# Attention output: heads projected from the raw products, scaled by row and summed afterwards

### Which function is being tuned?

```python
# x (2, 1024, 128); 16 heads of 64; one key and value head for all
h = layernorm(x) * (1 + ca) + sa
q = rope(h @ Wq) * 64 ** -0.5;  k, v = split(h @ Wkv);  k = rope(k)
attn = softmax(where(causal, -big, q @ k.T))      # per head
x = x + ga * (concat_heads(attn @ v) @ Wo)        # Wo (1024, 128)
h = layernorm(x) * (1 + cb) + sb
x = x + gb * sum_e(comb[:, e] * (h @ expert_w[e].T + expert_b[e]))   # top 2 of 8
```

### What was edited?

The reciprocals are no longer spread and multiplied into `o_raw`. ScalarE copies the sums to `sums_sb`, `sT` transposes them, and VectorE takes the reciprocals there, one per query row and head (16 columns). `wo` is now one stage per group: it takes the raw products and projects each head by itself, 64 rows deep, into 8 blocks of 128 columns in PSUM. ScalarE reads the 8 blocks, each scaled with its head's reciprocal per row, into `heads_out`; VectorE sums the 8 and adds the result to `x_sb`. `rT`, `picks`, `take`, `wo_more`, `pick_row` and `oT` go. The fixed first and last parts of the order (`EARLY`, `LATE`, written out in the kernel) and the buffers of the last stages (`HOMES`) are listed anew. The lists are left out of the diff; in them `picks` is gone, each `rT` is an `sT`, and each `wo` is two stages, mostly next to one another. The end of `LATE` reads after the change:

```diff
@@ -180,8 +181,9 @@
 
     for p in range(1, PARTS - 1):
         at(before, 2 * p + 2, "sums", p, 0, 2)
-        at(after, 2 * p + 2, "rT", p, 0, 2)
-        at(before, 2 * p + 3, "wo", p)
+        at(after, 2 * p + 2, "sT", p, 0, 2)
+        for g in range(2):
+            at(before, 2 * p + 3, "wo", p, g)
 
     for p in range(3, PARTS):
         jobs = [("max", p, m) for m in range(len(max_jobs(p)))]
@@ -245,14 +247,14 @@
             order.append(("unit", G, i))
             order += jobs[len(jobs) * i // n:len(jobs) * (i + 1) // n]
             if (G, i) == (GROUPS - 1, 3):
-                order.append(("rT", 15, 0, 1))
+                order.append(("sT", 15, 0, 1))
             if i < gaps:
                 order += small[len(small) * i // gaps:len(small) * (i + 1) // gaps]
         order += sorted(before[G], key=rank) + [("pv", G)] + after[G]
-    order += [("norm2", 7), ("sums", 15, 1, 2), ("pv_more", 31, 1), ("norm2T", 7), ("rT", 15, 1, 2), ("pv_more", 31, 2),
+    order += [("norm2", 7), ("sums", 15, 1, 2), ("pv_more", 31, 1), ("norm2T", 7), ("sT", 15, 1, 2), ("pv_more", 31, 2),
               ("router", 7)]
     order += [("top", 7, k) for k in range(TOPS)]
-    order += [("pv_more", 31, 3), ("wo", 15), ("combT", 7), ("take", 15), ("wo_more", 15), ("stats2", 8), ("bias", 7),
+    order += [("pv_more", 31, 3), ("wo", 15, 0), ("combT", 7), ("wo", 15, 1), ("stats2", 8), ("bias", 7),
               ("expert", 6, 1), ("mix", 6, 1, 0, EXPERTS), ("norm2", 8), ("expert", 7, 0), ("norm2T", 8),
               ("mix", 7, 0, 0, 4), ("router", 8), ("expert", 7, 1)]
     order += [("top", 8, k) for k in range(4)]
@@ -265,9 +267,9 @@
 
 
 
-HOMES = {("sums", 15, 1, 2): 2, ("norm2T", 7): 1, ("rT", 15, 1, 2): 2, ("router", 7): 1, ("wo", 15): 1,
-         ("combT", 7): 3, ("bias", 7): 0, ("expert", 6, 1): 2, ("expert", 7, 0): 1, ("norm2T", 8): 2,
-         ("router", 8): 0, ("expert", 7, 1): 3, ("combT", 8): 0, ("bias", 8): 2}
+HOMES = {("sums", 15, 1, 2): 1, ("norm2T", 7): 3, ("sT", 15, 1, 2): 2, ("router", 7): 1, ("wo", 15, 0): 1,
+         ("wo", 15, 1): 2, ("combT", 7): 3, ("bias", 7): 1, ("expert", 6, 1): 0, ("expert", 7, 0): 2,
+         ("norm2T", 8): 1, ("router", 8): 1, ("expert", 7, 1): 3, ("combT", 8): 1, ("bias", 8): 2}
 
 
 PV_PARTS = {GROUPS - 1: (0, 2, 4, 6, 8)}
@@ -278,7 +280,7 @@
 
 
 FILLS = {"mod": 1, "gates": 1, "norm1T": 1, "tab": 1, "kv": 1, "q0": 1, "q": 1, "max": 1, "mT": 1, "pv": 0, "sums": 1,
-         "rT": 1, "wo": 1, "norm2T": 1, "router": 1, "combT": 1, "bias": 1, "expert": 2, "unit": 0}
+         "sT": 1, "wo": 1, "norm2T": 1, "router": 1, "combT": 1, "bias": 1, "expert": 2, "unit": 0}
 BUFFERS = 4
 
 
@@ -309,7 +311,7 @@
 def masks_in_units():
 
     found = {}
-    on_pe = [stage for stage in ORDER if stage[0] in FILLS or stage[0] in ("ones", "pv_more", "wo_more")]
+    on_pe = [stage for stage in ORDER if stage[0] in FILLS or stage[0] in ("ones", "pv_more")]
     for stage, following in zip(on_pe, on_pe[1:]):
         if stage[0] == "max" and following[0] == "unit":
             p, m = stage[1:]
@@ -405,9 +407,10 @@
         P_sum = sb("P_sum", [T, 2, 2, N])
         P_rest = sb("P_rest", [T, N])
         o_raw = sb("o_raw", [2 * DH, 2, PAIRS, T])
-        recips = sb("recips", [T, T])
-        pick_row = sb("pick_row", [T, 4, 2, DH])
-        oT = sb("oT", [2 * DH, 2, PAIRS, T])
+        sums_sb = sb("sums_sb", [T, T])
+        recips = sb("recips", [T, 2, 4, 4])
+        heads_out = sb("heads_out", [T, 2, 8, DIM])
+        heads_sum = sb("heads_sum", [T, 2, DIM])
 
         logits = sb("logits", [T, B, EXPERTS])
         sorted_l = sb("sorted_l", [T, B, 8])
@@ -431,7 +434,8 @@
         loaded = {n: sem(f"loaded_{n}") for n in ("x0", "x1", "c", "mod0", "mod1", "ident", "halves", "wkv", "wq0", "wq1", "wo", "we", "late")}
         rows_loaded = [sem("rows_loaded0"), sem("rows_loaded1")]
         wq_turned, wq_backward = sem("wq_turned"), sem("wq_backward")
-        pick_ready, q_first = sem("pick_ready"), sem("q_first")
+        q_first = sem("q_first")
+        heads_summed, x_added = sem("heads_summed"), sem("x_added")
         consts_ready, ones_ready = sem("consts_ready"), sem("ones_ready")
         half_ready = sem("half_ready")
         masks_ready = sem("masks_ready")
@@ -750,39 +754,26 @@
                                                         P_rest[:, e * BANK + i * T:e * BANK + (i + 1) * T],
                                                         start=False, stop=(i == 3))
                     last.then_inc(filled, 1)
-                elif name == "rT":
-
+                elif name == "sT":
                     _, p, g0, g1 = stage
                     wait_taken(pe, ("sums", p, g0, g1))
-                    if p == 0:
-                        pe.wait_ge(pick_ready, 1)
-                    to, filled = take(stage)
-                    for i in range(4):
-                        for g in range(g0, g1):
-                            rows = slice(g * DH, (g + 1) * DH)
-                            last = nc.tensor.matmul(to[:, g * BANK + i * T:g * BANK + (i + 1) * T],
-                                                    pick_row[rows, i].rearrange("p e d -> p (e d)"), recips[rows, :],
-                                                    start=True, stop=True)
+                    to, filled = take(stage)
+                    nc.tensor.transpose(to[:, 0:T], sums_sb[:], ident_sb[:]).then_inc(filled, 1)
+                elif name == "wo":
+
+                    _, p, g = stage
+                    b = p % 2
+                    if p < 2 and g == 0:
+                        pe.wait_ge(wo_scaled, p + 1)
+                    wait_taken(pe, ("pv", 2 * p + g))
+                    to, filled = take(stage)
+                    for n in range(4):
+                        pair = 4 * g + 2 * (n % 2) + n // 2
+                        for e in range(2):
+                            rows = slice(e * DH, (e + 1) * DH)
+                            last = nc.tensor.matmul(to[:, e * BANK + n * T:e * BANK + (n + 1) * T],
+                                                    o_raw[rows, p % 2, 4 * g + n, :], wo_g[rows, b, pair, :], start=True, stop=True)
                     last.then_inc(filled, 1)
-                elif name in ("wo", "wo_more"):
-                    p = stage[1]
-                    b = p % 2
-                    if p < 2:
-                        pe.wait_ge(wo_scaled, p + 1)
-                    last_part = p == PARTS - 1
-                    to, filled = take(stage) if name == "wo" else (X[AT["wo", p][0]], full[AT["wo", p][0]])
-                    halves = range(2) if not last_part else range(1) if name == "wo" else range(1, 2)
-                    for g in halves:
-                        if last_part:
-                            wait_taken(pe, ("rT", p, g, g + 1))
-                        elif g == 0:
-                            wait_taken(pe, ("rT", p, 0, 2))
-                        for n in range(4 * g, 4 * g + 4):
-                            pair = 4 * g + 2 * (n % 2) + n // 2 % 2
-                            last = nc.tensor.matmul(to[:, 0:DIM], oT[:, p % 2, n, :], wo_g[:, b, pair, :],
-                                                    start=(n == 0), stop=(n == PAIRS - 1))
-                    if halves[-1] == 1:
-                        last.then_inc(filled, 1)
                 elif name == "norm2T":
                     n = stage[1]
                     t, batches = POSTS[n]
@@ -889,13 +880,24 @@
                         nc.scalar.copy(wq_sb[:, 2 * h:2 * h + 2].rearrange("p g s c d -> p g c s d"),
                                        wq_raw[:, h * BANK:(h + 1) * BANK].rearrange("p (g c s d) -> p g c s d", g=2, c=4, s=2))\
                             .then_inc(wq_turned, 1)
-                elif name == "picks":
-                    act.wait_ge(loaded["ident"], 16)
-                    for g in range(2):
-                        rows = slice(g * DH, (g + 1) * DH)
-                        last = nc.scalar.copy(pick_row[rows], ident_sb[rows, rows].rearrange("p (e x) -> p x e", e=2)[:, 0:4, :]
-                                              .unsqueeze(3).to_broadcast([DH, 4, 2, DH]))
-                    last.then_inc(pick_ready, 1)
+                elif name == "sums":
+                    _, p, g0, g1 = stage
+                    from_ = wait_full(act, stage)
+                    if p >= 1:
+                        wait_full(act, ("sT", p, 0, 1) if g0 == 1 else ("sT", p - 1, 0, 2))
+                    rows = slice(g0 * DH, g1 * DH)
+                    nc.scalar.copy(sums_sb[rows, :], from_[rows, 0:T]).then_inc(free_of(stage), 1)
+                elif name == "wo":
+                    _, p, g = stage
+                    from_ = wait_full(act, stage)
+                    wait_taken(act, ("sT", p, 0, 2) if p < PARTS - 1 else ("sT", p, g, g + 1))
+                    if p >= 1:
+                        act.wait_ge(heads_summed, 2 * (p - 1) + g + 1)
```

(103 more changed lines are left out.)

### What does the profiler show before the change?

How to read it: one execution, slowest core, us unless ns; L and a number is a source line. 1 busy time by engine, 2 the same in 40 slices (tenths; PEclk the granted TensorE clock), 3 DMA queues, 4 the chain that set the end, 5 groups by cost and what they waited for, 6 DMA issues and landing times. The chain is left out here.

```text
span 536.9 us, 9773 instructions
## 1 busy us (share of the span) xinstructions
PE 520.1 (97%) x3794; PEld 294.1 (55%) x3794; DVE 362.3 (67%) x650; ACT 224.8 (42%) x331; POOL 366.3 (68%) x266
## 2 busy tenths in 40 slices
PE   7999999999999999999999999999999999999994
PEld 6767755656455645645565554555444544544552
DVE  2787769879676848668686677586586472727546
ACT  2644364444534434442563263444263273362411
POOL 3557893684577948678776886796885878874601
PEclk8999999999999999999999999999999999999988
DMA  6712021110111010100101001001000000000000
GB/s 170 191 41 60 15 62 46 26 40 12 34 34 32 11 36 2 39 7 11 35 0 41 6 2 44 1 1 40 1 7 6 1 0 2 1 5 7 1 5 15
DMA packets 26380, 14.62 MB, mean 27 GB/s; under 512 B 16344, under 2 KB 22240, under 8 KB 26336
## 3 DMA queue, kind: packets, MB, share of 16 engines
q1 hardware_dynamic: 25232, 13.85, 10.8%
q10 hardware_dynamic: 1104, 0.17, 0.2%
HBM read 5.61 MB, written 1.05 MB: 12 GB/s over the span
## 5 line engine op out<-in xcount | busy, mean ns | idle before, releaser
L1292 POOL TENSOR_TENSOR P_sum<-P_sum,P 128x1024 f32<-128x1024 f32 x74 | 177.1, 2393 | 11.4 <-ACT P L872 0.9
L872 ACT ACTIVATE P<-X 128x1024 f32<-128x1024 f32 x144 | 146.3, 1023 | 72.0 <-PE X L569 70.8
L1005 DVE TENSOR_REDUCE max_part<-X 128x2 f32<-128x1024 f32 (+3 forms) x108 | 126.6, 1183 | 49.7 <-PE X L633 30.2
L569 PE MATMUL X<-qT,kT 64*128 64x512 f32 x576 | 149.6, 595 | 0.0
L591 PE MATMUL X<-P,v_sb 128*64 128x512 f32 x560 | 128.0, 604 | 0.0
L615 PE MATMUL X<-k_r,q_r 64*128 64x512 f32 (+3 forms) x384 | 104.5, 580 | 0.6 <-DVE q_sin L1098 0.4
L1282 POOL TENSOR_SCALAR_AFFINE_SELECT P<-P 128x1024 f32<-128x1024 f32 x28 | 30.6, 1093 | 74.9 <-ACT P L872 74.9
L1289 POOL TENSOR_TENSOR P_sum<-P 128x1024 f32<-128x1024 f32 x28 | 66.3, 2366 | 17.3 <-ACT P L872 16.3
L591 PEld LDWEIGHTS X<-P,v_sb 128*64 128x64 f32 x560 | 38.1, 138 | 71.6 <-issue 69.4
L951 ACT COPY o_raw<-X 128x512 f32<-128x512 f32 x32 | 18.6, 586 | 137.0 <-PE X L591 137.0
L562 PE MATMUL X<-shift,ones_r 64*128 64x512 f32 x288 | 69.9, 478 | 3.8 <-ACT P L872 2.0
(11 more groups left out here) (121 smaller groups left out, 546.0 us busy)
## 6 DMA issues: line engine op xcount, KB each, us to landing
qT<-q_cos SPq DMA_DIRECT2D x112, 64.0 KB, 2.0
rows<-sin_k_dram SPq DMA_DIRECT2D x24, 64.0 KB, 2.4
out_dram<-out_sb SPq DMA_DIRECT2D x16, 64.0 KB, 1.6
x_sb<-x_dram SPq DMA_DIRECT2D x2, 384.0 KB, 4.8
rows<-cos_k_dram SPq DMA_DIRECT2D x8, 64.0 KB, 2.3
P<-wq_dram SPq DMA_DIRECT2D x2, 256.0 KB, 3.6
P<-wo_dram SPq DMA_DIRECT2D x1, 512.0 KB, 6.9
P<-expert_w_dram SPq DMA_DIRECT2D x1, 512.0 KB, 7.7
```

Source lines behind the costliest of these rows:

```text
L569: last = nc.tensor.matmul(to[:, e * BANK:(e + 1) * BANK], kT[rows, b, kb * T:(kb + 1) * T], qT[rows, j % 2, b, :, 2 * g:2 * g + 2, :], sta ...
L872: nc.scalar.activation(P[u % RING][:], X[AT["unit", G, i][0]][:], ACT.Exp, scale=SCALE).then_inc(probs, 1)
L1005: nc.vector.tensor_reduce(max_part[:, int(c0 > 0), :, i0:i1], chunks, AX.X, ALU.max)\
L1292: nc.gpsimd.tensor_tensor(total, total, P[u % RING][:], ALU.add).then_inc(summed, 1)
```

### How long did it take before?

| | before |
|---|---|
| median of 3 runs | 538.89 us (538.88 to 539.57) |
| profiled execution, its own time | 538.67 us |
| its span | 536.9 us |
| TensorE (PE) busy | 520.1 us (97%) |
| VectorE (DVE) busy | 362.3 us (67%) |
| ScalarE (ACT) busy | 224.8 us (42%) |
| GpSimd (POOL) busy | 366.3 us (68%) |
| mean granted clock of TensorE | 0.99 |

### Faster or slower?

Change in run time: +6.0%.

The changed kernel takes 573.22 us (median of 4 runs, 569.94 to 574.61) against 538.88 us before. The ratio is 1.0598, 95% interval 1.0556 to 1.0641: slower by 34 us, where 5.5 us less were forecast. The profiled execution took 572.12 us, its span is 570.3 us. One execution among those of the experiments (559.55 us, of the kernel with 8 scaled blocks, no sum and the addition later) ran in a slower state and is left out, so that kernel has three runs and not four.

What follows compares the result with a forecast made beforehand. TensorE was taken to bound the kernel. Its saving of 12 us, less 3.5 us at the end and 3 us of blocking in the middle, gave -5.5 us, so 533.4 us; range 527.5 to 541.

Steps and rivals of the forecast that it cites:

- TensorE bounds the kernel, and what is taken from its queue comes off the end: TensorE, 520.1 of 536.9 us busy: time taken off its queue shortens the kernel if its four PSUM buffers come free in time.
- the forecast saving: On TensorE, without the matmuls that spread reciprocals: net 0.76 us per part, over 16 parts -12 us.
- ScalarE's scaling, 3.3 us a stage: On ScalarE, 8 tiles of 128x128 per stage at 0.41 us each: 3.3 us, 104 us in all.
- VectorE works about 10 us more: On VectorE, a 1.2 us reduction and an addition replace wide reciprocal, product and addition: about 10 us more in all.
- Blocking costs 3 us, since long value products cover it in late parts and little is due in early ones: In the middle, maxima behind the projection hold their buffers; late value products cover that, little does in early parts: +3 us.
- the way to the other side: The same blocking at 0.4 us lost in TensorE per stage: 32 stages give back 13 us, 543 us; chance of slower 0.23.
- It costs because VectorE's in-order queue stands until ScalarE is through: At each projection VectorE's queue stands through ScalarE's 3.3 us, and the maxima behind hold their buffers; priced within the 3 us.
- The tail, +3.5 us: At the end, from last raw product copy to x complete: 5.8 us of matmuls, scaling, reducing and adding instead of 2.3.

### Why was the prediction wrong?

The main cause: before, a part's projection was one stage, and one VectorE addition of 0.29 us freed its PSUM buffer, 16 times. Now it is two stages; each holds its buffer for 2.1 us of ScalarE's scaling and then takes 2.6 us of VectorE for sum and addition, 32 times, in queues that also have to free the four buffers that TensorE fills in turn. With seven of the eight scaled blocks and the sum left out, the kernel took 534.8 us; with the scaling back 552.9; with the sum too 573.2. That is 38 us where the prediction put 3 us in the middle and 3.5 us at the end.

The sum over steps, on medians: new first list of the order +6.7, new form of the projection with one scaled block -12.2, the other seven blocks +18.1, sum +20.3, together +33 us of the measured 34. The steps were measured beside kernels before of 538.88 to 540.23 us, so each is good to a microsecond or two.

Below, a group is one of the 32 sets of 8 heads and 128 query rows, in the order in which the kernel works on them; each has one stage of the projection.

- *TensorE bounds the kernel, and what is taken from its queue comes off the end*: held, as far as it went. The kernel with one scaled block and no sum was 12.2 us faster than the old form under the same first list; the forecast saving was 12 us. That the two agree so closely is luck: 0.76 us was forecast for each of 16 parts, and the traces have none of it up to group 16, 8.3 us between groups 16 and 28 and 5.0 behind, where the last list of the order also differs.
- *ScalarE's scaling, 3.3 us a stage*: overpriced, from activations in pairs with two operands per partition, 0.41 us each. Sixteen blocks in a row took 4.25 us, 0.27 each and 2.1 us a stage. Of activations with immediate scale and bias the Trainium skill ("ScalarE: Activation LUTs", section "What ACT_TABLE_LOAD costs") says 186 ns plus 0.833 ns per element, about 93 more per pointer operand, and an overlap of about 93 back to back. By these figures of the Trainium skill an estimate for one block is 0.29 us; the trace has 0.27.
- *VectorE works about 10 us more*: it was 40.9 us (362.3 to 403.2). The reduction was priced as the maxima, 1.2 us; it reads its eight heads 512 bytes apart and took 1.94 us. With the eight heads laid side by side it took 1.22. The addition was priced 0.3 us and took 0.68 in the mean. But the price of the reduction is not what failed: with it at 1.22 us the kernel still took 571.2 us.
- *Blocking costs 3 us, since long value products cover it in late parts and little is due in early ones*: this is the step that failed, and the largest. The mechanism was named, also as the way to the other side, but at 0.4 us a stage. Measured up to group 28, the changed kernel needs 30.5 us more than the one with one scaled block and no sum, over 26 stages 1.2 us each. The long products do not cover it: between groups 16 and 28, where they run 4.5 to 6.2 us, the changed kernel needs 237.1 us and the other 222.2, which is 1.2 us for each of 12 stages; up to group 16 it is 1.1 for each of 14.
- *It costs because VectorE's in-order queue stands until ScalarE is through*: at most half of it. Moving VectorE's sum behind the next product gave back the sum's 8 us between groups 16 and 28, but lost 11 us between groups 4 and 16, and the whole was 578.2 us. The scaling costs mostly or wholly elsewhere: with the sum left out and the addition moved, VectorE's wait for ScalarE fell from 57.7 to 17.0 us, and the kernel took 553.8 us for 552.9. Between groups 16 and 28 it took 229.8 us for 229.9, against 222.2 with one block; ahead of group 16 the move itself costs some 5 us, so a small gain may be hidden there. What the traces show instead is the PSUM buffer: TensorE stood 8.8 us for buffers that ScalarE was reading, and not once in the kernel with one block. Between groups 16 and 28 these waits are 4.7 of the 4.9 us by which TensorE's idle time grew.
- *No price for idle TensorE beyond the idle time*: missing from the sum. From one scaled block to all eight, TensorE's idle time grew by 10.5 us (21.7 to 32.2) and its busy time by 7.1 (511.9 to 518.9) with the same matmuls, while the mean granted clock fell from 0.984 to 0.974. There is no fixed rate: with the sum on top idle time grew by another 15.4 us and busy time by 3.8, at 0.972.
- *The tail, +3.5 us*: +5.0 us by the timeline, 7.3 for 2.3. It was priced for one stage, but both of the part stand there, as the end of the list shows: ScalarE scales 16 blocks in 4.25 us where 3.3 were put, and VectorE reduces twice, 1.89 us each.
- *The new lists of the order* had no term at all. The first cost 6.7 us when the old form ran under it (547.0 for 540.2 us). What the last list does by itself was not tried.

What stays open: how the 18 us of the scaling divide outside groups 16 to 28; and why the sum costs 20 us, when moving it gave its share back in one stretch and not in another, and shortening it by 23 us of VectorE's time gave next to nothing.
